# Attention states by recurrence: keys weighted once per tile, the running state summed on VectorE

## The diff under test

Keys of tile s are weighted once, for tile s+1 only (three weightings a batch instead of six; in the first batch two of them on GpSimd and one on ScalarE). TensorE makes three separate sums a batch, 24 products instead of 48. VectorE forms the states: it copies the first sum to SBUF, and each further state is the one before times a factor, plus the next sum read out of the PSUM bank. The copies by ScalarE (L933) go. On VectorE the states of the first batch stand behind the weights of tile 0, those of the later batches behind the sums of the last tile of the batch ahead and before that batch's head statistics. The table `fac` of exponents is laid out anew: three factors for queries, three for keys, two for passing a state on.

```diff
@@ -62,7 +62,7 @@
 LONG = 2
 BUSY = (4, 6, 4, 6)
 CBUFS = 6
-KW_POOL = 3
+KW_POOL = 2
 STATE_LIMIT, DECAY_LIMIT = 99.0, 80.0
 
 
@@ -144,7 +144,7 @@
         zsel = carve(region3, at, (NQ, P))
         decay = carve(region3, at, (2, H, P))
         prob = carve(region3, at, (2, H, P))
-        kw = carve(region3, at, (6, H, DH))
+        kw = carve(region3, at, (NQ - 1, H, DH))
         hs = carve(region3, at, (2, NQ - 1, 2, 2, DV))
         late = 2 * WCOLS - n2
         tot_at = NJ * T - 2 * NQ * H * DV
@@ -237,7 +237,7 @@
         av = carve(small, at, (NT, H))
         cumS = carve(small, at, (NT, H))
         emx = carve(small, at, (NT, H))
-        fac = carve(small, at, (9, B, H))
+        fac = carve(small, at, (8, B, H))
         den = carve(small, at, (NQ, H))
         neghalf = carve(small, at, (1,))
         shift = horner[:, 0:B * NQ]
@@ -674,9 +674,8 @@
             pool.wait_ge(fac_done, 1)
             pool.wait_ge(ld_ctx, 16 * (1 + H))
 
-            pairs = [(s, c) for c in range(1, NQ) for s in range(c)]
-            for n, (s, c) in enumerate(pairs[0:KW_POOL]):
-                ins = pool.tensor_tensor(kw[:, n], vaug[:, s, :, 0:DH], bc(fac[:, NQ - 1 + n, 0, :], 2, [P, H, DH]), ALU.mult)
+            for n in range(KW_POOL):
+                ins = pool.tensor_tensor(kw[:, n], vaug[:, n, :, 0:DH], bc(fac[:, NQ - 1 + n, 0, :], 2, [P, H, DH]), ALU.mult)
             ins.then_inc(kw_first, 1)
 
             def head_weights(u):
@@ -926,14 +925,6 @@
             act.activation(fac, fac, ACT.Exp).then_inc(fac_done, 1)
             act.activation(emx, emx, ACT.Exp).then_inc(fac_done, 1)
 
-            def states(b):
-                wait_filled(act, ("H", b))
-                for par in range(2):
-                    r = slice(64 * par, 64 * par + 64)
-                    ins = act.copy(hs[r, b % 2, :, :, par, :], ps(("H", b))[r, 0:(NQ - 1) * 2 * DV].rearrange(
-                        "p (c h d) -> p c h d", c=NQ - 1, h=2))
-                drain(("H", b), ins)
-
             def decays(i):
                 wait_filled(act, ("nm", i))
                 if i >= 2:
@@ -961,13 +952,11 @@
                 else:
                     act.wait_ge(ld_ctx, 16 * (1 + H))
                     act.wait_ge(fac_done, 1)
-                pairs = [(s, c) for c in range(1, NQ) for s in range(c)]
                 for n in some:
-                    s, c = pairs[n]
                     for h in range(H):
-                        ins = act.activation(kw[:, n, h, :], vaug[:, NQ * b + s, h, 0:DH], ACT.Identity,
+                        ins = act.activation(kw[:, n, h, :], vaug[:, NQ * b + n, h, 0:DH], ACT.Identity,
                                              scale=fac[:, NQ - 1 + n, b, h:h + 1])
-                if n == len(pairs) - 1:
+                if n == NQ - 2:
                     ins.then_inc(kw_done, 1)
 
             def norm2_apply(u):
@@ -977,21 +966,18 @@
                     row = xtok[:, i, 0:D]
                     ins = act.activation(row, row, ACT.Identity, bias=shift2[:, i:i + 1], scale=scale2[:, i:i + 1])
                 ins.then_inc(x2_done, 1)
-            weigh_keys(0, range(KW_POOL, NQ * (NQ - 1) // 2))
+            weigh_keys(0, range(KW_POOL, NQ - 1))
             decays(0)
-            states(0)
             for i in range(NT):
                 b, c = divmod(i, NQ)
                 if i + 1 < NT:
                     decays(i + 1)
-                    if c == NQ - 1:
-                        states(b + 1)
                 if i in RANK_AT:
                     router_exp(RANK_AT[i])
                 if i in TURN_AT:
                     norm2_turned(TURN_AT[i])
                 if b + 1 < B and c in (1, 2):
-                    weigh_keys(b + 1, range(3 * c - 3, 3 * c))
+                    weigh_keys(b + 1, range(2 * c - 2, c + 1))
                 if SPLIT_HI <= i < SPLIT_HI + WPARTS:
                     if i == SPLIT_HI:
                         act.wait_ge(w_loaded, 16)
@@ -1301,13 +1287,12 @@
             wait_filled(dve, "R")
             rend = ps("R")[:, :].rearrange("p (q b n) -> p q b n", q=NQ, b=B)
             av4 = av.rearrange("p (b q) h -> p b q h", b=B)
-            n = NQ - 1
+            last = NQ - 2
+            link(dve.tensor_copy(fac[:, 2 * last + 2:], rend[:, 0:last, :, 0:H]))
             for c in range(1, NQ):
-                link(dve.tensor_tensor(fac[:, c - 1], rend[:, c - 1, :, 0:H], mS[:, c, :, 0:H], ALU.subtract))
-                for s in range(c):
-                    ins = dve.tensor_tensor(fac[:, n], av4[:, :, s, :], rend[:, c - 1, :, 0:H], ALU.subtract)
-                    n += 1
-            drain("R", ins)
+                dve.tensor_tensor(fac[:, c - 1], rend[:, c - 1, :, 0:H], mS[:, c, :, 0:H], ALU.subtract)
+                dve.tensor_tensor(fac[:, last + c], av4[:, :, c - 1, :], rend[:, c - 1, :, 0:H], ALU.subtract)
+            drain("R", dve.tensor_tensor(fac[:, 2 * last + 2:], fac[:, 2 * last + 2:], rend[:, 1:last + 1, :, 0:H], ALU.subtract))
             wait_drained(dve, "R")
             wait_drained(dve, "cum")
             for q in range(NQ):
@@ -1327,6 +1312,23 @@
                                   bc(headneg[2][:, :], 2, [P, H, P]), ALU.mult).then_inc(mneg_done, 1)
             dve.wait_ge(fac_done, 2)
             link(dve.tensor_scalar(fac[:, 0:NQ - 1], fac[:, 0:NQ - 1], DH ** -0.5, None, ALU.mult))
+
+            def states(b):
+                wait_filled(dve, ("H", b))
+                made = ps(("H", b))[:, 0:(NQ - 1) * 2 * DV].rearrange("p (c k d) -> p c k d", c=NQ - 1, k=2)
+                for c in range(NQ - 1):
+                    for par in range(2):
+                        r = slice(64 * par, 64 * par + 64)
+                        here, before = (hs[r, b % 2, n, :, par, :] for n in (c, max(c - 1, 0)))
+                        if c == 0:
+                            ins = dve.tensor_copy(here, made[r, c])
+                        for k in range(2 if c else 0):
+                            h = 2 * k + par
+                            ins = dve.scalar_tensor_tensor(here[:, k, :], before[:, k, :], fac[r, 2 * NQ - 3 + c, b, h:h + 1],
+                                                           made[r, c, k, :], ALU.mult, ALU.add)
+                    if c < NQ - 2:
+                        link(ins)
+                drain(("H", b), ins)
 
             def weights(i):
                 b, c = divmod(i, NQ)
@@ -1470,6 +1472,7 @@
 
             dve.wait_ge(consts_done, 1)
             weights(0)
+            states(0)
             for i in range(NT):
                 b, c = divmod(i, NQ)
                 if i + 1 < NT:
@@ -1478,6 +1481,8 @@
                     norm2_scale(b - 1)
                     head_stats(b)
                 sums_of(i)
+                if b + 1 < B and c == NQ - 1:
+                    states(b + 1)
                 if b and c == 0:
                     head_apply(b - 1)
                 if b >= 2 and c == 1:
@@ -1895,15 +1900,11 @@
                 pe.wait_ge(kw_first, 1)
                 pe.wait_ge(vones_done, 1)
                 o = claim(("H", b))
-                n = 0
-                for c in range(1, NQ):
+                for s in range(NQ - 1):
                     for h in range(H):
                         r = slice(64 * (h % 2), 64 * (h % 2) + 64)
-                        col = ((c - 1) * 2 + h // 2) * DV
-                        for s in range(c):
-                            mm = pe.matmul(o[r, col:col + DV], kw[:, n + s, h, :], vaug[:, NQ * b + s, h, :],
-                                           start=(s == 0), stop=(s == c - 1))
-                    n += c
+                        col = (s * 2 + h // 2) * DV
+                        mm = pe.matmul(o[r, col:col + DV], kw[:, s, h, :], vaug[:, NQ * b + s, h, :], start=True, stop=True)
                 fill(("H", b), mm)
 
             def front(i):
```

## The program it belongs to

```python
log_fg = jax.nn.log_sigmoid(fg)
cums = concatenate([zeros, cumsum(log_fg)])          # per batch and head
log_D = cums[..., :, None] - cums[..., None, :] + ig[..., None, :]   # where t <= s
max_log_D = max(log_D, axis=-1)
D = exp(log_D - max_log_D)
C = (qh @ kh.T / sqrt(DH)) * D
normalizer = maximum(abs(C.sum(-1)), exp(-max_log_D))
h = (C / (normalizer + 1e-6)) @ vh                   # then a norm per head
```

## The kernel as it stood

| what | value |
| --- | --- |
| median of 3 runs | 767.2 us (762.76 to 768.12) |
| the profiled execution's own time | 757.7 us |
| its span | 756.2 us |
| its mean granted TensorE clock | 0.913 |
| PE busy | 642.4 us (85%) |
| DVE busy | 410.5 us (54%) |
| ACT busy | 247.8 us (33%) |
| POOL busy | 284.5 us (38%) |

### One profiled run, no edit

How to read it: one execution, slowest core, us unless ns; L and a number is a source line. 1 busy time by engine, 2 the same in 40 slices (tenths; PEclk the granted TensorE clock), 3 DMA queues, 4 the chain that set the end, 5 groups by cost and what they waited for, 6 DMA issues and landing times.

```text
span 756.2 us, 14039 instructions
## 1 busy us (share of the span) xinstructions
PE 642.4 (85%) x3888; PEld 517.8 (68%) x3889; DVE 410.5 (54%) x1219; ACT 247.8 (33%) x487; POOL 284.5 (38%) x196
## 2 busy tenths in 40 slices
PE   6999999997599868230999999999999999999960
PEld 2555768885366646230788888888888888888850
DVE  2466756655628687871345555545354454555534
ACT  3555522112386442240222424242322322322214
POOL 7000010001105646768111665728374174751122
PEclk9999999999599689655899999999999999999995
DMA  9100026004000006233411143331515115111126
GB/s 292 27 0 2 1 101 123 1 1 173 2 1 1 29 1 237 85 126 106 182 31 28 28 145 77 115 107 28 184 31 188 31 27 193 28 28 30 28 28 222
DMA packets 37332, 58.01 MB, mean 77 GB/s; under 512 B 13360, under 2 KB 33456, under 8 KB 36016
## 3 DMA queue, kind: packets, MB, share of 16 engines
q1 hardware_dynamic: 24528, 43.01, 16.4%
q0 software_dynamic: 7008, 9.25, 7.1%
q10 hardware_dynamic: 5760, 5.33, 2.6%
HBM read 42.81 MB, written 14.76 MB: 76 GB/s over the span
## 4 chain that ended last, share of the span: by engine, by line
PE 71%; DVE 9%; POOL 5%; issue 5%; ACT 5%; DMA 2%; SPq 2%; POOLq 0%; DVEq 0%; ACTq 0%
PE bank L2024 26%; PE bank L2044 12%; PE bank L1660 7%; PE bank L1801 4%; PE bank L2034 4%; POOL experts_w L773 3%; PE bank L1786 2%; PE bank L1670 2%; PE bank L1789 2%; PE bank L1943 1%; PE bank L1904 1%; PE bank L1946 1%; PE bank L2010 1%; POOL small L660 1%; ACT region L1074 1%
## 5 line engine op out<-in xcount | busy, mean ns | idle before, releaser
L2024 PE MATMUL bank<-experts_w,experts_x 128*128 x912 | 230.7, 402 | 4.0 <-POOL experts_w L773 2.3
L2024 PEld LDWEIGHTS bank<-experts_w,experts_x 128*128 128x128 f32 x912 | 167.2, 190 | 40.3 <-issue 5.2
L1592 DVE TENSOR_TENSOR region<-region,bank 128x512 f32<-128x512 f32 x76 | 52.2, 687 | 174.5 <-ACT region L1024 174.5
L784 POOL DMA_INDIRECT total<-region,rid x38 | 59.0, 1553 | 196.7 <-DVE region L1606 148.2
L2044 PE MATMUL bank<-experts_w 128*128 x912 | 127.6, 289 | 1.6 <-DVE experts_w L1596 0.9
L1024 ACT ACTIVATE region<-bank 128x512 f32<-128x512 f32 x76 | 45.3, 597 | 247.1 <-PE bank L2024 247.1
L2044 PEld LDWEIGHTS bank<-experts_w 128*128 128x128 f32 x912 | 113.7, 191 | 2.1 <-issue 2.1
L773 POOL TENSOR_TENSOR experts_w<-wstage,experts_w 128x3072 f32 x12 | 83.4, 6953 | 0.4
L660 POOL TENSOR_TENSOR small<-small 128x4 f32<-128x4 f32 (+4 forms) x18 | 25.3, 1407 | 134.4 <-DVE small L1211 98.3
L1660 PE MATMUL bank<-xcol,region 128*128 128x512 f32 x128 | 57.5, 607 | 8.7 <-DMA xcol<-in_xT 7.1
L1097 DVE SCALAR_TENSOR_TENSOR region<-bank,convw,region 128x511 f32<-128x511 f32 (+2 forms) x48 | 35.9, 749 | 36.9 <-ACT region L828 35.0
(11 more groups left out here) (313 smaller groups left out, 923.3 us busy)
## 6 DMA issues: line engine op xcount, KB each, us to landing
wstage<-in_w_exp SPq DMA_DIRECT2D x8, 3072.0 KB, 10.8
region<-slots ACTq DMA_DIRECT2D x40, 130.0 KB, 2.1
xcol<-in_xT SPq DMA_DIRECT2D x4, 512.0 KB, 6.9
xtok<-in_x SPq DMA_DIRECT2D x1, 2048.0 KB, 12.3
region<-in_ctxT SPq DMA_DIRECT2D x1, 2048.0 KB, 8.9
region<-in_ctx SPq DMA_DIRECT2D x4, 512.0 KB, 8.9
region<-total SPq DMA_DIRECT2D x4, 512.0 KB, 5.5
out<-region SPq DMA_DIRECT2D x4, 512.0 KB, 2.9
```

Of the source, the lines that this page charges most:

```text
L784: pool.indirect_dma_start(out=total, out_offset=bass.IndirectOffsetOnAxis(ap=rid[:, s:s + 1], axis=0), in_=yout[:, s], in_offset=None, com ...
L1592: dve.tensor_tensor(hmid[:, u], gsil[:, u], bank[2 * u + 1][:, :], ALU.mult).then_inc(mid_done, 1)
L2024: mm = pe.matmul(bank[2 * u + m][:, :], (xTh, xTl)[a][:, s, k, :], moving(off, w, m * KD * F + k * F + u * HALF, HALF), start=(k == 0 and ...
```

## Forecast, written ahead of the run

The prediction took the attention as a relay between engines, changed only where the four batches begin. From 767.2 us, its terms 0 - 1.1 + 0.3 + 0.4 gave -0.4 us; it forecast 766.6 us, range 760.5 to 771.5 us.

## On the chip

New time over old: 1.0146, so slower.

The changed kernel takes 774.7 us (median of 10 runs, 771.0 to 780.0) where the kernel before takes 764.9 us (10 runs, 757.5 to 768.9): 1.0146 times as long, 95% interval 1.010 to 1.019. It is slower, by about 10 us.

The account below looks back on a forecast made before the run.

Parts of the forecast that it names:

- The experts and the rest are untouched: Outside the four places where a batch begins, the rest of the 767.2 us, the experts above all, stays as it was.
- VectorE's new step takes 1.7 us: At each batch, two copies and eight sums, 0.14 to 0.2 us each, partly overlapped, about 1.7 us with links between states.
- First batch: nothing gained: Products end 1.6 us earlier, but VectorE is free only at 207.4 and its states end at 209.1, as ScalarE's copies did.
- Second batch: 2.8 us of ScalarE's and TensorE's time saved: Second batch's start: TensorE's 1.2 us wait for key weights and half of its 3.14 us of products go, 2.8 us.
- Then 1.7 us back for states ahead of the statistics: Second batch: states stand in VectorE's queue ahead of the head statistics, costing 1.7 us; net gain 1.1 us.
- Third and fourth batch: 0.3 and 0.4 us lost: Third: states partly hide in a stall, 0.3 us lost. Fourth: 1.3 us gained against 1.7 us of states, 0.4 us lost.
- The sum, -0.4 us, and the likeliest case: Whole kernel: 0 - 1.1 + 0.3 + 0.4 = -0.4 us; likeliest no measurable difference, within 1% at chance 0.86.
- its strongest way to the other side: At batch changes states hold up scores, TensorE idles, its clock falls, about 775 us; slower by over 1% at chance 0.07.

## Review

### Why the prediction was wrong

Forecast were 766.6 us, within 760.5 to 771.5, and no measurable difference (the forecast's terms add up to 766.8); measured are 774.7 us, 1.5% more than before. The step that failed is the wait of TensorE for VectorE's states: it stood in none of the terms, and neither did the clock behind it.

The main cause is TensorE's clock. At the second tile of every batch TensorE waits for the states in SBUF before it begins the scores. Before, ScalarE had them ready almost in time (a wait of 0.42 us in the first batch, none recorded in the others). In the changed kernel VectorE makes them, behind its other work, and TensorE stands still for 2.98, 2.50, 3.79 and 2.53 us. Behind each of these waits the granted clock is at or near its lower level, 1.2 GHz (0.50, 0.50, 0.56 and 0.50 of full speed over the next 2 to 3 us): eight score products take 1.03 to 1.23 us, where they take 0.71 us at 2.4 GHz. In the later three batches it was at full speed just ahead of the wait; in the first it was low already and stayed so. With throwaway products put into those waits, and VectorE's work unchanged, the kernel took 764.0 us, 1.0016 times the time before (0.998 to 1.005), and the attention (from the gate's second step, a 128 x 64 operation of VectorE, to the sums of the last tile) 121.3 instead of 129.5 us, against 118.2 us before: 8.2 of the 11.3 us that it had lost. The Trainium skill ("TensorE: Matmul & The Clock Gate", section "HAM oscillation — how this bites in real kernels") tells of a kernel in which waits for a DMA between bursts of products drop the array's clock to half again and again. This trace agrees in kind, though the waits are for VectorE: in the second batch 1.00 of full speed was granted ahead of the wait and 0.50 behind it, with 1.23 against 0.71 us for the same products.

Point by point:

- *The experts and the rest are untouched*: right. From the last attention tile to the end it is 448.6 us before and 448.9 us after.
- *VectorE's new step takes 1.7 us* (ten half-wide operations at 0.14 to 0.2 us): wrong in size. It takes 2.6 us; the eight sums alone 1.98 us, one every 0.25 us. The estimate made narrow operations cheaper in proportion, but a sum of 64 x 65 takes 280 ns, where an operation of another kind with 128 x 130 elements took 283 ns. The Trainium skill ("VectorE: DVE Perf Modes", the section on the TRN2 errata) says that VectorE's operations with an SBUF source are slowed by a fixed cost per instruction, so that small ones suffer most; the sums have such a source, and their 280 ns agree as far as that a narrow one isn't cheap.
- *First batch: nothing gained*: wrong, and the step that mattered, as it recurs in each batch. The ends of the states were reckoned, and what TensorE does meanwhile was not. It waited 2.98 us, then ran its next products at half clock, and the first tile's sums came 3.5 us later, counted from the start of the attention.
- *Second batch: 2.8 us of ScalarE's and TensorE's time saved*: right, and a little more. From the sums of the first tile to those of the fourth it is 14.5 us before and 11.1 us after. With the same savings and the copies left to ScalarE, the attention up to the sums of the fourth tile fell from 37.4 to 32.2 us. *Then 1.7 us back for states ahead of the statistics*: right in kind; the next four tiles take 2.8 us longer, and still do with the waits filled and the clock at full speed, so here VectorE's own time is the cost.
- *Third and fourth batch: 0.3 and 0.4 us lost*: wrong. The third lost 1.4 us, the fourth 7.0 us, in which the granted clock was 0.74 against 0.93; with the waits filled the fourth is 4.5 us shorter than that.
- *The sum, -0.4 us, and the likeliest case*: wrong, because every term was a duration at the clock of the kernel before. The prediction did name the mechanism, as its strongest way to the other side: states hold up scores, TensorE idles, its clock falls, about 775 us. It gave slower by over 1% a chance of 0.07. The wait could be read off the trace of before: TensorE is at the scores of the second batch's second tile at 227.2 us, while VectorE only begins the sums of the tile ahead at 226.8 us, and its states stand behind them. So even 1.7 us of states would have made TensorE wait:

```profile
226.78 0.42 DVE L1359 TENSOR_TENSOR region<-region,bank 128x260 f32<-128x260 f32 x1 [2.19 <-PE bank L1946]
227.21 0.72 PE L1928 MATMUL bank<-xcol,region 64*128 64x128 f32 x8
```

VectorE's step has a price of its own: with the waits filled the attention takes 121.3 us, and 114.2 us with plain copies on ScalarE and no passing on of states, at about the same mean granted clock (0.80 and 0.78). But the halved products and key weights pay for about 4 us of it (114.2 against 118.2 us before). So the attention's 11.3 us are, from one trace of each kernel, 8.2 us that filling the waits gives back and 7.1 us of VectorE's step, less 4.0 us of savings. In the timed runs the kernel with filled waits and the one with copies on ScalarE take 764.0 and 762.1 us, both within 0.5% of before.

Keeping the clock up isn't the only remedy. With two plain copies on VectorE in place of the ten operations, and so shorter waits, the kernel took 764.9 us, and the attention of its one trace 124.1 us at a mean granted clock of 0.67, below the changed kernel's 0.71.

How much of the clock's loss falls to which batch stays open, above all in the fourth. There, from the sums of tile 11 to those of the last tile, the variant with two plain copies on VectorE was as slow as the changed kernel (33.8 us, against 26.8 before), although TensorE waited only 1.03 us, and from one execution to the next the clock also varies by chance (0.93 and 0.88, 26.8 and 28.7 us, in two traces of the kernel before). How much of the timed differences lies ahead of the attention stays open too: its start varied between 189.4 and 196.5 us over the traces. That the scores could go ahead of the wait for the states wasn't tried.

### What to carry to other kernels

Where work moves from an engine that had it ready to one that is in the queue, ask what TensorE does in the meantime, and reckon the products behind a new wait at half the clock as well. A sum of durations from the old profile holds only while the granted clock holds. Don't take a VectorE operation of half the width at half the price: here ten narrow ones took 2.6 us, and two copies of 64 x 390 elements that move the same sums 1.1 us.

### What was not expected of the hardware

- Much of the price of the waits came after them: with some 10 us of idle time filled with products that do nothing, and the states no sooner ready, the kernel was about 10 us shorter in the timed runs and its attention 8.2 us shorter in the trace. TensorE's idle time for the states fell from 11.8 to 2.2 us, and the attention's granted clock rose by 0.07 to 0.13 in each stretch.
- A sum of 64 x 65 elements with a PSUM operand took 280 ns, a multiplication of 128 x 130 with one 283 ns; copies of 64 x 130 and 64 x 390 out of PSUM took 288 and 559 ns.
- The clock dips by chance as well: two executions of the same kernel reached the attention 6.8 us apart (189.4 and 196.2 us), with 0.94 and 0.77 of the clock granted from 100 to 130 us. One trace of each kernel would have put these 7 us down to the change.
